# Convolutional attention hybrid on eight cores: the end of the dynamic convolution in another order, and the quantised feed-forward in finer blocks with fused steps

## Time and profile before

| | |
|---|---|
| median of 3 runs | 558.94 us (557.08 to 568.65) |
| profiled execution, own time | 559.12 us |
| its span, slowest core | 557.4 us (cores 546.8 to 557.4 us) |
| TensorE busy | 425.9 us (76%) |
| VectorE busy | 390.0 us (70%) |
| ScalarE busy | 228.6 us (41%) |
| GpSimd busy | 154.3 us (28%) |
| input range fully known | at about 406 us |
| hidden values done, maximum taken | at about 440 us |
| output range known | at about 466 us |

### The profile page before, as it was taken

One profiled execution on the slowest core, in us unless ns is written; L12 is line 12 of the kernel. 1 busy time (PEld: TensorE's weight loads), 2 busy tenths in 40 slices (PEclk: granted clock), 3 DMA queues, 4 the chain that ended last, 5 costly groups with the idle time before them and its releaser, 6 DMA issues.

```text
span 557.4 us, 7343 instructions; the slowest of 8 cores (546.8 to 557.4 us)
## 1 busy us (share of the span) xinstructions
PE 425.9 (76%) x2469; PEld 307.1 (55%) x2469; DVE 390.0 (70%) x866; ACT 228.6 (41%) x469; POOL 154.3 (28%) x191
## 2 busy tenths in 40 slices
PE   3479799989788999899978699936518371775997
PEld 3343437379565766666856577835313070453796
DVE  5899637555776677777395959979877898863432
ACT  3355422152154559866762101000428740652331
POOL 4110114230106002355318643584200253000100
PEclk9659779788688799999967589977659766867799
DMA  5400005746786554320054125690000036500000
GB/s 132 98 2 1 0 0 171 239 127 184 219 239 159 144 143 143 86 62 3 31 185 170 56 91 194 204 281 16 2 0 0 0 108 130 159 0 2 0 3 14
DMA packets 36145, 52.96 MB, mean 95 GB/s; under 512 B 6374, under 2 KB 32060, under 8 KB 35084
## 3 DMA queue, kind: packets, MB, share of 16 engines
q1 hardware_dynamic: 34108, 48.95, 29.9%
q10 hardware_dynamic: 2000, 3.54, 2.1%
HBM read 37.42 MB, written 12.44 MB: 89 GB/s over the span
## 4 chain that ended last, share of the span: by engine, by line
PE 43%; DVE 30%; SPq 8%; DMA 6%; ACT 6%; issue 4%; POOL 2%; ACTq 0%; DVEq 0%; POOLq 0%
PE ps L1181 6%; PE ps L1252 4%; PE ps L1196 4%; PE ps L1492 3%; DVE arena L2407 3%; SPq L597 3%; PE ps L1236 3%; PE ps L1482 3%; DMA arena<-in_L_ffn_b_dram 2%; PE ps L1022 2%; PE ps L992 2%; SPq L585 2%; SPq L609 2%; DVE nmx L1895 2%; DVE arena L2323 2%
## 5 line engine op out<-in xcount | busy, mean ns | idle before, releaser
L1895 DVE TENSOR_REDUCE nmx<-ps 128x2 f32<-128x512 f32 x96 | 63.2, 679 | 30.7 <-PE ps L961 30.2
L1516 ACT ACTIVATE arena<-ps 128x512 f32<-128x512 f32 x96 | 56.1, 589 | 50.6 <-PE ps L979 50.0
L961 PE MATMUL ps<-k_slot,q_slot 112*128 112x256 f32 x192 | 46.8, 335 | 3.5 <-ACT arena L1653 2.2
L979 PE MATMUL ps<-q_slot,k_slot 114*128 114x256 f32 x192 | 45.8, 326 | 3.4 <-DMA q_slot<-nmx_rows 2.5
L961 PEld LDWEIGHTS ps<-k_slot,q_slot 112*128 112x128 f32 x192 | 33.5, 214 | 12.4 <-issue 4.6
L1181 PE MATMUL ps<-arena,wqkv 96*96 96x512 f32 x64 | 37.1, 738 | 2.1 <-ACT arena L1588 2.1
L979 PEld LDWEIGHTS ps<-q_slot,k_slot 114*128 114x128 f32 x192 | 32.7, 210 | 9.1 <-ACT arena L1516 4.9
L870 POOL TENSOR_TENSOR arena<-arena 96x256 f32<-96x256 f32 x30 | 20.7, 725 | 54.0 <-ACT arena L1698 54.0
L2266 DVE TENSOR_TENSOR arena<-arena 128x1728 f32<-128x1728 f32 x16 | 32.9, 2073 | 0.1
L992 PE MATMUL ps<-arena 128*17 128x256 f32 x384 | 27.9, 412 | 0.0
L1698 ACT ACTIVATE arena<-arena,dw_sb 96x256 f32<-96x256 f32 x60 | 26.6, 497 | 0.3 <-POOL arena L877 0.3
(11 more groups left out here) (339 smaller groups left out, 1052.3 us busy)
## 6 DMA issues: line engine op xcount, KB each, us to landing
arena<-v_rows SPq DMA_DIRECT2D x16, 864.0 KB, 6.4
q_slot<-scr_q_top SPq DMA_DIRECT2D x12, 192.0 KB, 4.4
k_slot<-scr_k_top SPq DMA_DIRECT2D x12, 192.0 KB, 3.5
arena<-in_L_ffn_w_dram SPq DMA_DIRECT2D x1, 2304.0 KB, 13.2
q_slot<-arena SPq DMA_DIRECT2D x18, 96.0 KB, 3.0
res<-in_x_dram SPq DMA_DIRECT2D x4, 384.0 KB, 6.4
v_rows<-arena SPq DMA_DIRECT2D x8, 192.0 KB, 2.0
arena<-in_L_ffn_w_dram SPq DMA_DIRECT2D x1, 1536.0 KB, 9.9
```

Source lines behind the costliest of these rows:

```text
L961: last = nc.tensor.matmul(ps[:, SCORE_BANKS[j % 3], st * S:(st + 1) * S], q[0:-2, st * P:(st + 1) * P], k[0:-2, :], start=True, stop=True)
L979: last = nc.tensor.matmul(ps[:, 2 + i % 2, tt * S:(tt + 1) * S], k[:, tt * P:(tt + 1) * P], q[:, :], start=True, stop=True)
L1516: nc.scalar.activation(probs[:, i % 8, :], ps[:, 2 + i % 2, :], ACT.Exp).then_inc(a.p_ready, 1)
L1895: vec.tensor_reduce(mine, ps[:, SCORE_BANKS[j % 3], :].rearrange("p (t s) -> p t s", s=S), AX, ALU.max, negate=True).then_inc(a.mx_ready, 1)
```

```diff
-    ACT_ROUNDS = 4
+    CELLS = 12
+    ACT_BOTH, ACT_FIRST = (0, 1), 2
+    POOL_FIRST = (3, 4, 5)
...
+            return cells + (cells > 0) + (cells == CELLS)
...
+        def cell_pieces(cell):
+            return 2 if cell in (0, CELLS - 1) else 1
...
-        BESIDE = {4: ([("mix", 4), ("part", (5, 0)), ("values", 4)], [("gate", 4), ("norm", 6)]),
-                  5: ([("turn", 6), ("part", (5, 1)), ("part", (5, 2)), ("values", 5)], [("gate", 5), ("norm", 7)]),
-                  6: ([("turn", 7)], []),
...
-                  9: ([("part", (7, 1)), ("part", (7, 2))], [("gate", 7)]),
-                  10: ([("values", 7)], []),
-                  11: ([("kernels", 3)], [("maxima", 3), ("weights", 3)]),
-                  13: ([], [("ranges", 0)])}
-        SUMMED = 5
-        SLIDING = [("stats", 7)]
+        CONV_BANK, KERN_BANK, VALUES_BANK, FINAL_BANK = {4: 7, 5: 4, 6: 7, 7: 4}, 0, 1, 6
+        SUMMED, SWAPPED = 3, 4
+        SLIDING = [("stats", 7), ("values", 4), ("part", (5, 1)), ("finish", 0), ("slide", 4), ("part", (5, 2)), ("gate", 4), ("turn", 6),
+                   ("values", 5), ("slide", 5), ("part", (6, 0)), ("second", 2), ("norm", 7), ("gate", 5), ("turn", 7), ("finish", 1),
+                   ("part", (6, 1)), ("slide", 6), ("kernels", 2), ("range", 2), ("part", (6, 2)), ("maxima", 2), ("round", 2), ("slide", 7),
+                   ("values", 6), ("exponents", 2), ("weights", 2), ("second", 3), ("part", (7, 0)), ("range", 1), ("gate", 6), ("finish", 2),
+                   ("part", (7, 1)), ("part", (7, 2)), ("slide", 9), ("slide", 8), ("second", 4), ("values", 7), ("sum", 3), ("gate", 7),
+                   ("kernels", 3), ("final_norm", 0), ("final_norm", 1), ("finish", 3), ("sum", 4), ("maxima", 3), ("exponents", 3),
+                   ("weights", 3), ("final", 0), ("slide", 11), ("final", 1), ("slide", 10), ("second", 5), ("final_norm", 2),
+                   ("final_norm", 3), ("finish", 4), ("sum", 5), ("extremes", 0), ("extremes", 1), ("slide", 13), ("final", 2), ("final", 3),
+                   ("slide", 12), ("second", 6), ("final_norm", 4), ("extremes", 2), ("sum", 6), ("extremes", 3), ("finish", 5), ("slide", 15),
+                   ("final", 4), ("slide", 14), ("final_norm", 5), ("second", 7), ("final", 5), ("finish", 6), ("sum", 7), ("extremes", 4),
+                   ("extremes", 5), ("finish", 7), ("quantise", 0), ("final_norm", 6), ("final_norm", 7), ("final", 6), ("final", 7),
+                   ("extremes", 6), ("extremes", 7)]
+        def used(half):
+            return half + 1 if half // 2 < SWAPPED else half if half % 2 else half + 2
...
-                sp.wait_ge(sp_conv, NB)
                 sp.wait_ge(att.pv_done, 3 * NB)
                 sp.dma_start(f_w1[:, :, :], A["L2_ffn_w1"].rearrange("(j p) c -> p j c", p=P)).then_inc(f_loaded, 16)
                 sp.dma_start(f_w2[:, :, :], by_chunk("L2_ffn_w2")).then_inc(f_loaded, 16)
...
-            load_weights()
+                if b == 3:
+                    load_weights()
             sp.wait_ge(v_stored[(NB - 1) % 2], 16 * (NB // 2))
-            for half in (2 * NB - 2, 2 * NB - 1):
+            for half in (2 * NB - 1, 2 * NB - 2):
                 load_windows(half)
-            sp.wait_ge(f_hq_ready, 2 * NJ)
+            sp.wait_ge(f_hq_ready, 4 * NBLK)
...
                 sum_values(half)
...
+            def final_power(b):
+                pool.wait_ge(ln2f.veps_ready, ln2f.index + b + 1)
+                tiles = bass.ds(b * 2, 2)
+                step(pool.tensor_tensor(rstd[:, tiles], veps[:, tiles], negh[:, 0:2], ALU.pow))
+                pool.tensor_tensor(bnst[:, tiles, 1], bnst[:, tiles, 0], rstd[:, tiles], ALU.mult).then_inc(ln2f.rstd_ready, 1)
...
             pool.wait_ge(f_pow, 1)
             pool.tensor_tensor(fs[0:CH, 8:10], fs[0:CH, 4:6], posh[0:CH, 0:2], ALU.pow)
             pool.tensor_tensor(fs[0:CH, 10:12], fs[0:CH, 6:8], negh[0:CH, 0:2], ALU.pow).then_inc(f_powd, 1)
-            round_hidden()
-            for b in range(0, NB):
-                pool.wait_ge(f_oused, b + 1)
-                o_b = o_t[:, bass.ds(b * 2, 2), :]
-                pool.tensor_tensor(o_b, o_b, f_b2row.unsqueeze(1).to_broadcast([P, 2, C]), ALU.add).then_inc(f_obias, 1)
+            pool.wait_ge(f_xs, 1)
...
+                cols = slice(nb * BLK, (nb + 1) * BLK)
+                for kc in range(KC):
+                    pool.tensor_scalar(u_t[:, kc, cols], u_t[:, kc, cols], fs[0:CH, 30 + kc:31 + kc], MAGIC, ALU.mult, ALU.add)\
+                        .then_inc(f_hround_pool, 1)
+            pool.wait_ge(f_hs, 2)
+            for nb in range(NBLK):
...
+                for j in POOL_FIRST:
...
...
+                if b == 1:
+                    pe.wait_ge(sp_ca, 7)
+                for kc in range(KC):
+                    for st in range(2):
+                        last = nc.tensor.transpose(ps[0:CH, FINAL_BANK + b % 2, kc * S + st * P:kc * S + (st + 1) * P],
+                                                   o_norm[:, b % 2, st, kc * CH:(kc + 1) * CH], ident[:, :])
+                last.then_inc(ln2f.tr_ready, 1)
+            follow(turn=turn_norm, part=convolve, kernels=kernels, values=conv_values, sum=sum_window, final=final_turn,
                    quantise=turn_weights)
...
-            pe.wait_ge(f_w1q, 1)
             pe.wait_ge(ln2f.ut_ready, ln2f.first + NB + 2)
-            for kc in range(KC):
-                for j in range(NJ):
-                    at = kc * HID + j * P
-                    last = nc.tensor.transpose(ps[0:CH, 1 + at // 512, at % 512:at % 512 + P],
-                                               f_w1s[:, j, kc * CH:(kc + 1) * CH], ident[:, :])
-            last.then_inc(f_w1tr, 1)
+            for i in range(NJ // 2):
+                pe.wait_ge(f_w1q, i + 1)
+                for kc in range(KC):
+                    for j in range(2):
+                        last = nc.tensor.transpose(ps[0:CH, 1 + i, (2 * kc + j) * P:(2 * kc + j + 1) * P],
+                                                   f_w1s[:, 2 * i + j, kc * CH:(kc + 1) * CH], ident[:, :])
+                last.then_inc(f_w1tr, 1)
...
-                    pe.wait_ge(f_gelu, nb * NJ + j + 1)
+            for cell in range(CELLS):
+                pair, j = divmod(cell, NJ)
+                after(pe, f_gelu, gelus(cell - 3))
+                for half in range(2):
+                    nb = 2 * pair + half
+                    pe.wait_ge(f_xq_ready, nb + 1)
                     for kc in range(KC):
-                        last = nc.tensor.matmul(ps[:, j, :], f_w1t[:, kc, j * P:(j + 1) * P],
-                                                xq[:, kc, bass.ds(nb * BLK, BLK)], start=kc == 0, stop=kc == KC - 1)
+                        last = nc.tensor.matmul(ps[:, 2 * (cell % 4) + half, :], f_w1t[:, kc, j * P:(j + 1) * P],
+                                                xq[:, kc, nb * BLK:(nb + 1) * BLK], start=kc == 0, stop=kc == KC - 1)
...
+            pe.wait_ge(f_hs, 3)
             for b in range(NB):
-                pe.wait_ge(f_hq_ready, NJ * (1 + 2 * b // NB))
+                pe.wait_ge(f_hq_ready, 4 * (b // 2 + 1))
+                pe.wait_ge(f_hq_act, 2 * (b // 2 + 1))
                 for st in range(2):
+                    part = ps[:, b, st * C:(st + 1) * C]
+                    nc.tensor.matmul(part, ones[0:1, :], f_b2row[0:1, :], start=True, stop=False)
                     for j in range(NJ):
-                        last = nc.tensor.matmul(ps[:, b, st * C:(st + 1) * C], hq[:, j, b * S + st * P:b * S + (st + 1) * P],
-                                                f_w2t[:, j, :], start=j == 0, stop=j == NJ - 1)
+                        last = nc.tensor.matmul(part, hq[:, j, b * S + st * P:b * S + (st + 1) * P],
+                                                f_w2t[:, j, :], start=False, stop=j == NJ - 1)
                 last.then_inc(f_omm, 1)
...
-                  .then_inc(f_w2t_ready, 1)
-            nc.scalar.activation(f_s2row[:, :], ps[:, 5, 0:C], ACT.Copy).then_inc(f_w2t_ready, 1)
+                      hooks((tuple(i + 1 for i in TURN_AT), copy_norm),
+                            *((TAPS_AT + n, lambda b, n=n: multiply_taps(b, n)) for n in range(SPREAD)),
+                            (EXPONENTS_AT, kernel_exponents), (tuple(i + 1 for i in VALUES_AT), copy_values)))
+            def round_w2(_):
+                act.wait_ge(f_w2q_ready, 1)
+                for kc in range(KC):
+                    nc.scalar.activation(f_w2q[:, kc, :], f_w2[:, kc, :], ACT.Identity, bias=fs[0:CH, 60:61], scale=fs[0:CH, 78 + kc:79 + kc])
+                for kc in range(KC):
+                    last = nc.scalar.activation(f_dcs[:, kc, :], ident[0:CH, 0:CH], ACT.Identity, scale=fs[0:CH, 76 + kc:77 + kc])
+                last.then_inc(f_w2q_ready, 1)
+            def final_norm(b):
+                act.wait_ge(ln2f.rstd_ready, ln2f.first + b + 1)
+                act.wait_ge(ln2f.tr_ready, ln2f.first + b + 1)
```

(183 more changed lines are left out.)

166 lines of the change are left out of this document (63 added, 103 removed).

## The result

The changed kernel takes 567.93 us (median) against 558.01 us before: 1.0158 times the time before, 95% interval 1.0119 to 1.0198. A program on all eight cores now and then takes some per cent longer, whatever the kernel (here 584.99 us in one execution after, with one die at a granted clock of 0.74), and the ratios leave such executions out. The spans of the profiled executions, on their slowest cores, are 557.4 us before and 566.9 us after, 9.5 us apart.

| stretch | before, us | after, us | difference |
|---|---|---|---|
| start to input range known | 405.9 | 404.9 | -1.0 |
| to hidden values done | 33.7 | 29.7 | -4.0 |
| to output range known | 25.9 | 39.8 | +13.9 |
| to the end | 91.9 | 92.5 | +0.6 |

The account below looks back on a forecast made before the run. The prediction took VectorE to bind most of about 300 to 466 us, with a TensorE stretch at the last convolutions. Gains of 16 + 4 + 1 + 4 = 25 us, less about 1 us, gave 535 us, range 522 to 547 us.

Parts of the forecast that it names:

- quantisation and output together: Stage after the hidden values: output starting after one block in four, fused scaling and maximum, against bias matmuls; 4 us gained.
- strongest case against itself: Engines wait for one another, TensorE's sums turn critical, bias matmuls bind the output: 561 us; within 2% 0.09, slower 0.03.
- VectorE's work (18 us): Quantisation and output: fused scaling and maximum leave VectorE some 18 us where the stage took 23.6 us.
- The earlier start: Output starts after one block of quantisation in four instead of one half, about 3.5 us earlier.
- input range known 16 us earlier: End of the convolution: final norm and extremes moved beside the windows, so the input range is known 16 us earlier.
- tap sums, normalisations and weight rounding: Convolution work taken from VectorE: about 6.6 us, about 6 us and about 3 us.
- small steps: Small steps added by the change, about 1 us taken off the summed gain.
- Weight in pieces and zero point off the chain: Feed-forward: weight in three pieces and zero point off the chain, about 4 us gained.
- The wide maxima: Hidden stage: ten double-width reductions and four as before, about 15 us instead of 24 taking 16.09 us; 1 us gained.

## Why the prediction was wrong

**Where the time went.** The main cause is the output bias, which the change moved from GpSimd to TensorE as one fp32 matmul over a single row for each of 16 tiles. TensorE's output stage took 32.2 us without a gap, at a granted clock of 0.50 (1.2 GHz) throughout: 16 tiles of 0.93 us for the bias and 1.07 us for the six bf16 matmuls. The stretch from the hidden maximum to the output range went from 25.9 to 39.8 us, more than the whole 9.5 us by which the span grew. With the bias matmuls left out the changed kernel took 553.2 us instead of 567.9, with the whole output stage of before put back 552.5 us, and the new output stage alone, put into the kernel before, took 573.8 us against 559.4 us.

**Price and clock.** With the same number of bias matmuls, of the same columns and type, but over 128 rows (identity times the row), the kernel took 552.7 us: the clock rose to 0.99 some 5 us into the stage. With two one-row matmuls in bf16 instead of one in fp32 it took 560.2 us, at 0.50 throughout. From its first to its last matmul, TensorE's output took 32.2 us as changed, 24.0 us with the bf16 rows, 16.1 us with 128 rows and 12.6 us without a bias matmul (pauses included). So the one-row form goes with the low clock, whatever its type. The 16.1 us between one row and 128 rows aren't all clock, though. At the same 0.50 the second tile with 128 rows took 1.65 us (0.69 for the bias, 0.96 for the six) and one with a single row 2.00 us; over 16 tiles that makes, as an estimate, 6 us for the form's price at the low clock, and it leaves 10 us for the clock, the larger part. The Trainium skill's page "TensorE: Matmul & The Clock Gate", section "What's actually happening", says that the gate opens by how busy TensorE has been recently. The trace doesn't bear that out if busy means occupied time: here TensorE was occupied for 32 us on end at 1.2 GHz, and the measurement decides. By what else the gate goes isn't settled: the identity form loads weights over all rows and also streams data on all rows, and the two weren't told apart.

**The step that failed, output.** The prediction counted a gain of 4 us for quantisation and output together, where the stretch grew by 13.9 us; that is 17.9 us of the 33.5 us between the forecast (24 us less) and the spans (9.5 us more). It named the bias matmuls and a low clock, and in its strongest case against itself it had them bind the stage, at 561 us in all; but it gave them no duration in the sum. It summed VectorE's work (18 us) as if VectorE still bound the stage. The profile of before had what was needed for a warning: between 440 and 450 us the clock was 0.50, and the last TensorE sum of the convolution took 6.13 us for nine fp32 matmuls of 192 columns, 0.68 us each, which makes 11 us for the 16 bias matmuls even without their effect on the clock. They took 14.9 us. The earlier start was right: the first output matmul came 6.1 us after the hidden maximum instead of 9.9 us, 3.8 us sooner where 3.5 us were forecast, and the fused scaling and maximum cost VectorE only 4.5 us in all. That VectorE then waited 19.8 us for TensorE took it all away.

**The step that failed, convolution.** The prediction had the input range known 16 us earlier. On the slowest cores it came 1.0 us earlier; the matmul that follows it came at 401.9 us on the mean of the eight cores, against 403.8 us. The sum had two terms wrong. First, it took 15.6 us from VectorE, in tap sums, normalisations and weight rounding, and set 1 us against that for small steps; between 297 and 405 us VectorE was busy 78.3 us instead of 87.9, 9.6 us less. One of the new small steps, which turns 128x2 means into the shift of the norm, took 5.7 us in eight instructions, from 0.17 to 1.75 us each. Second, the prediction left GpSimd out of the sum. GpSimd's queue adds up taps for images 5 to 7 (counted from 0) and then computes scale and shift of each, and everything behind it waits; it was busy 72.2 us instead of 59.9 in the same stretch. Its instruction for 128x384 elements, 0.99 us at its shortest, took 6.30 us once, and TensorE's last sum began at 389.9 us, behind a turn (389.0 us) that hung on ScalarE's norm and so on GpSimd. With GpSimd's sums cut to 8 of 192 channels, the matmul came at 392.9 us, 9.0 us earlier, the kernel took 560.0 us, and the eight small steps of VectorE took 1.4 us, 0.17 us each. The Trainium skill's page "SBUF — State Buffer", section "SBUF: two separate sides", says that VectorE's instructions with two SBUF inputs and GpSimd's share a port pair that one of them holds for a whole instruction. The trace agrees in kind: GpSimd's stretched instructions lie beside VectorE's two-input window multiplications. The longest isn't accounted for by that alone: it took 5.3 us more than at its shortest, beside two multiplications that took 3.8 us. With the thin sums stretching didn't go away either: an instruction of GpSimd for 128x2 elements, 0.19 us at its shortest, took 5.25 us once beside two such multiplications. How much of the 9.0 us is stretching and how much GpSimd's own work wasn't isolated.

**The smaller steps.** Weight in pieces and zero point off the chain were put at 4 us and gave 2.2 us (16.8 to 14.6 us from the input range to the first gelu). The wide maxima were put at 1 us and gave 1.8 us.

**A limit that wasn't foreseen.** Once the output stage is short, the load of the expert weight is on the chain: it took 16.7 us there without bias matmuls and 16.9 us with the 128-row form. It is issued when VectorE has cut the last block of hidden values, which the program puts behind the output of the first four images. In the changed kernel that was 18.5 us after the first output matmul, without bias matmuls 10.4 us and with the 128-row form 11.8 us. That fits with the last two kernels both taking 553 us, though TensorE's output was 3.5 us longer in one of them. The rest of the change is worth 1.3% and not the 4% forecast.

## What to carry to other kernels

Before moving a small addition to TensorE, write its matmuls out as time on the chain at the clock that the stretch has, number by number, and ask what they do to the clock: the same bias over 128 rows instead of one was worth 15 us here, and left out altogether it was worth no more than that. When work leaves the engine that seems to bind, sum up the queues of all the others in the same stretch, GpSimd too, with their stretched durations and not their quiet ones. And look for the next load or wait that stands within the hoped-for gain.

## What was not expected of the hardware

- TensorE was occupied for 32 us without a gap and its granted clock stayed at 0.50, with one fp32 one-row matmul before each six bf16 ones; with two bf16 one-row matmuls in its place it stayed at 0.50 for 24 us. With a 128-row matmul in its place the clock was 0.99 from about 5 us on, and even at 0.50 the fp32 bias matmul over 128 rows took 0.69 us where the one over a single row took 0.93 us.
- A VectorE reciprocal of a single row of 192 elements took 1.34 us, as long as the reduction of 128x1152 elements (1.34 us in the kernel before), and it stood on the chain ahead of the output.
- A GpSimd addition of 128x384 elements took from 0.99 to 6.30 us in one and the same execution, and a VectorE instruction for 128x2 elements from 0.17 to 1.75 us.
